# Transpose instruction for x, and six band loads issued by GpSimd, in a two-layer attention and convolution kernel

**Trace summary.** One profiled execution on the slowest core, in us unless ns is written; L12 is line 12 of the kernel. 1 busy time (PEld: TensorE's weight loads), 2 busy tenths in 40 slices (PEclk: granted clock), 3 DMA queues, 4 the chain that ended last, 5 costly groups with the idle time before them and its releaser, 6 DMA issues. The chain is left out here.

```text
span 3045.4 us, 158543 instructions
## 1 busy us (share of the span) xinstructions
PE 2741.9 (90%) x64857; PEld 2486.8 (82%) x64857; DVE 2281.3 (75%) x3787; ACT 1503.3 (49%) x2220; POOL 1716.2 (56%) x2324
## 2 busy tenths in 40 slices
PE   7969999998999998999999899999898999959999
PEld 3368888887888888888888788888888888849998
DVE  8967777776777776777777677777777777738888
ACT  3445555554555555555555455555554555513332
POOL 2046666766776666666667666766666666720000
PEclk9979999999999999999999999999999999979999
DMA  6647777777787777777777777777777777737777
GB/s 230 230 123 227 220 222 220 226 221 215 211 230 223 222 222 213 209 225 218 217 214 228 199 226 224 226 212 220 211 215 211 217 223 216 225 102 218 220 220 199
DMA packets 629672, 650.84 MB, mean 214 GB/s; under 512 B 46560, under 2 KB 461220, under 8 KB 625064
## 3 DMA queue, kind: packets, MB, share of 16 engines
q1 hardware_dynamic: 483496, 569.16, 63.2%
q10 hardware_dynamic: 145664, 73.41, 9.8%
HBM read 188.34 MB, written 152.06 MB: 112 GB/s over the span
## 5 line engine op out<-in xcount | busy, mean ns | idle before, releaser
L764 ACT ACTIVATE v_s<-ps_v 128x768 f16<-128x768 f32 x768 | 621.5, 809 | 861.6 <-PE ps_v L662 853.6
L849 DVE TENSOR_TENSOR v_s<-ps_v,v_s 128x768 f16<-128x768 f32 x768 | 734.5, 956 | 413.6 <-ACT v_s L764 396.5
L696 PE MATMUL ps_y<-band,vt 117*64 117x45 f16 (+1 forms) x40960 | 877.6, 205 | 137.6 <-issue 110.6
L696 PEld LDWEIGHTS ps_y<-band,vt 117*64 117x64 f16 x40960 | 812.3, 117 | 205.7 <-issue 126.9
L662 PE MATMUL ps_v<-wv_h,xn 128*128 128x128 f16 x9216 | 924.7, 222 | 32.9 <-issue 22.3
L905 POOL TENSOR_TENSOR an<-e,ri 128x648 f32<-128x648 f32 x256 | 483.6, 1889 | 653.7 <-issue 337.5
L662 PE MATMUL ps_v<-wv_l,xn 128*128 128x128 f16 x4608 | 830.5, 222 | 9.3 <-issue 9.2
L662 PEld LDWEIGHTS ps_v<-wv_h,xn 128*128 128x128 f16 x9216 | 747.3, 99 | 64.9 <-issue 27.1
L662 PEld LDWEIGHTS ps_v<-wv_l,xn 128*128 128x128 f16 x4608 | 457.5, 99 | 39.7 <-issue 17.6
L918 POOL TENSOR_TENSOR a_s<-an,a_s 128x648 f16<-128x648 f32 x256 | 375.9, 1468 | 92.5 <-ACT a_s L797 90.4
L672 PE MATMUL ps_l<-wq_h,xn 128*128 128x324 f16 x1024 | 305.1, 310 | 30.4 <-issue 15.1
(11 more groups left out here) (199 smaller groups left out, 3051.2 us busy)
## 6 DMA issues: line engine op xcount, KB each, us to landing
vt<-v_s SPq DMA_DIRECT2D x1024, 234.0 KB
a_scratch<-a_s SPq DMA_DIRECT2D x128, 648.0 KB, 6.0
vt<-v_s SPq DMA_DIRECT2D x256, 216.0 KB
band<-a_scratch SPq DMA_DIRECT2D x896, 50.6 KB
band<-a_scratch ACTq DMA_DIRECT2D x768, 50.6 KB
xc<-in_x SPq DMA_DIRECT2D x32, 1024.0 KB, 4.8
x_in<-in_x SPq DMA_DIRECT2D x256, 128.0 KB, 4.3
x_scratch<-x_s ACTq DMA_DIRECT2D x256, 128.0 KB, 4.2
```

Of the source, the lines that this page charges most:

```text
L696: last = pe.matmul(o[:, col:col + hi - lo, r:r + 3], vt[0:KT, slot // 2, t, row, 64 * h:64 * h + 64], win[:, h, l, lo:hi, :], start=tile = ...
L764: act.activation(vp[:, :, :, 0, :], ps_v[(u + g) % 2][:, 0:768].rearrange("p (q h d) -> p q h d", q=3, d=HD), ACT.Copy).then_inc(vhi_done, 1)
L849: dve.tensor_tensor(vp[:, :, :, 1, :], ps_v[(u + g) % 2][:, 0:768].rearrange("p (q h d) -> p q h d", q=3, d=HD), vp[:, :, :, 0, :], ALU.su ...
```

**Starting point.**

| what | before |
|---|---|
| time, median of 3 runs | 3059.39 us (3043.42 to 3063.01) |
| time of the profiled execution | 3047.23 us |
| its span | 3045.4 us |
| PE busy | 2741.9 us (90%) |
| PEld busy (weight loads, overlap PE) | 2486.8 us (82%) |
| DVE busy | 2281.3 us (75%) |
| ACT busy | 1503.3 us (49%) |
| POOL busy | 1716.2 us (56%) |
| value products L662, 128x128 f16, x13824 | 924.7 + 830.5 us busy |
| DMA queues q1 / q10, share of 16 engines | 63.2% / 9.8% |

**Task.**

```
def _csa(x, w_qkv, w_v, w_proj):
    att = jnp.einsum('bhwc,oc->bhwo', x, w_qkv)
    att = att.reshape(B, N, HEADS, K2, K2).transpose(0, 2, 1, 3, 4)
    att = jax.nn.softmax(att * scale, axis=-1)
    ...                                   # patches: the 9 shifted copies of padded x
    v = jnp.einsum('pij,bnpj->bnpi', w_v, v)
    out = jnp.einsum('bhnpq,bhnqd->bhnpd', att, v)
    ...                                   # each of the 9 outputs is added at its shift
    return jnp.einsum('bhwc,oc->bhwo', y, w_proj)
x = x + _L0_conv_ref(_gn(x), L0_conv_w_qkv, L0_conv_w_v, L0_conv_w_proj)
x = x + _L1_conv_ref(_gn(x), L1_conv_gamma, L1_conv_beta, L1_conv_W)
```

**Modification.** The two products with a matrix of zeros and ones that transpose x become the transpose instruction with the same operands. The six band loads of odd j are taken from ScalarE, where they were issued in the odd step, in two parts (4 and 2), and given to GpSimd, which issues all six after the end copies of the even step, one step earlier by its own count. GpSimd waits for the free half and for the written scratch before its square of x1. TensorE waits for two semaphores instead of one.

```diff
-                                last = pe.matmul(ps_m[:, 256 + r * W:256 + (r + 1) * W], x_in[:, slot, r, :],
-                                                 spread[:].rearrange("p j t -> p (j t)")[:, 1:W + 1], start=True, stop=True)
+                                last = pe.transpose(ps_m[:, 256 + r * W:256 + (r + 1) * W], x_in[:, slot, r, :],
+                                                    spread[:].rearrange("p j t -> p (j t)")[:, 1:W + 1])
...
-                                pe.wait_ge(s_ra[slot // 2], 16 * JT * (it + 1))
+                                pe.wait_ge(s_ra[slot // 2], 16 * (JT + 1) // 2 * (it + 1))
+                                pe.wait_ge(s_rp[slot // 2], 16 * (JT // 2) * (it + 1))
...
-                            if u % 2 == 1 and valid(i, u, -2):
-                                after(act, y_done, least(i, s - 4))
-                                load_bands(i, u, slice(0, 4))
...
-                            if u % 2 == 1 and valid(i, u, -2):
-                                load_bands(i, u, slice(4, 6))
...
+                        def load_bands(i, u):
+                            slot, it = place(i, u, -1)
+                            half = slot // 2
+                            av = a_d[half].rearrange("(j t) (q c) -> j q t c", j=JT, q=K2)
+                            for j in range(1, JT, 2):
+                                pool.dma_start(band[K2 * j:K2 * (j + 1), half, :, j:j + 3, :].rearrange("q t m c -> q t (m c)"),
+                                               av[j]).then_inc(s_rp[half], 16)
...
+                                if u % 2 == 0 and valid(i, u, -1):
+                                    pool.wait_ge(y_done, least(i, s - 4))
+                                    pool.wait_ge(s_wa[place(i, u, -1)[0] // 2], 16 * (place(i, u, -1)[1] + 1))
                                 pool.wait_ge(x1_done, s - 5)
...
+                            if u % 2 == 0 and valid(i, u, -1):
+                                if not valid(i, u, -6):
+                                    after(pool, y_done, least(i, s - 4))
+                                    slot, it = place(i, u, -1)
+                                    pool.wait_ge(s_wa[slot // 2], 16 * (it + 1))
+                                load_bands(i, u)
                             if valid(i, u, -6):
                                 pool.tensor_tensor(sum_p, sum_p, x1p, ALU.add).then_inc(sq_done, 1)
```

More of the change, by code:

```diff
@@ L528, in build_kernel @@
                 s_ra = [sem(f"band_loaded{k}", c) for k in range(2)]
+                s_rp = [sem(f"band_by_pool{k}", c) for k in range(2)]
                 s_st = [sem(f"x1_stored{k}", c) for k in range(4)]
@@ L747, in _ @@
                     def _(act):
[L748 to L755, removed]
                         def values_hi(i, u, g):
```

**Outcome.** Slower: a run takes 2.4% more time than it did.

The changed kernel takes 3120.26 us (median of 4 runs, 3112.91 to 3131.28) against 3055.18 us of the kernel before in the same comparison: the ratio is 1.0244, with a 95% interval of 1.0205 to 1.0284. It is slower by 65 us, where 2985 us were forecast.

A forecast was written before the change was run, and what follows sets the result against it. The prediction took TensorE, busy 90% of the span, to bound the stage. From 3059 us it took 70 for the transposes and about 4 for ScalarE, giving 2985 us, with a range of 2930 to 3180 us.

The forecast's parts named there:

- The cost of an issue: On GpSimd, each of the six band-load issues costs up to 0.8 us, so that six fit into its idle time.
- The slack: GpSimd has 3.0 us idle after the even step and some 2 us more before late row ends stop TensorE.
- the band data come neither much earlier nor later: The loads on GpSimd begin about when ScalarE's did, so the arrival of band data hardly moves.
- The transposes: On TensorE, one pass per tile at 0.13 us saves 0.35 us a step, 90 us, of which 70 count.
- the wait for band data as a fixed amount: TensorE's waits for band data, 56.4 us in 2,000 in one group, don't shrink with its work.
- TensorE bounds the stage: TensorE is busy 90% of the span; other engines cost time only where they let it stand.
- The 4 us for ScalarE: Taking the six loads, about 0.45 us each, off ScalarE gains about 4 us, as it has slack.
- The way to the slower side that was named: GpSimd issues of 1.1 us or more make row ends late, about 3,240 us; slower by over 1%: 0.33.

**Why the prediction was wrong.**

The forecast was 2985 us, a gain of about 70 us; measured were 3120.26 us against 3055.18, a loss of 65.

**The main cause.** The six loads, issued by GpSimd, cost about 80 us. With them alone the kernel is as slow as with the whole change, 3118.8 us, a ratio of 1.0244, and with the transposes alone it takes 3032.7 us, a ratio of 0.9973. What they cost is GpSimd's time in a loop that has no slack for it, and TensorE pays for it with waits for the row ends, 94.3 us in 2,000 where it was 1.6 us. With every load left where it was, and GpSimd held for 3.44 us in each pair of steps by additions nobody reads, the kernel took 3065.6 us, 33 us over the transposes alone. The 49 us that are still missing (ratio 1.0244 less 1.0082) fit a further 0.40 us of GpSimd in each pair that only the changed kernel has: its own part of the loop takes 11.21 us on average against 10.81, and 128 x 0.40 = 51 us. Of it 0.16 us come with the two waits that the change puts before the square of x1, and 0.22 us at the issues themselves. This second step is read from the traces; no run tested it.

**The cost of an issue was right.** It was said that an issue may cost GpSimd up to 0.8 us; the trace shows 0.58 us, six in 3.44 us. The two waits that stand before them were put at nothing.

**The slack was wrong, and this step failed.** It was said that GpSimd has 3.0 us idle after the even step and some 2 us more before late row ends stop TensorE, 5 us in all. Idle time there is, 5.1 us a pair before its normalisations:

```profile
L905 POOL TENSOR_TENSOR an<-e,ri 128x648 f32<-128x648 f32 x203 | 383.7, 1890 | 519.3 <-issue 267.5 <-DVE ri L842 136.4 <-DVE ri L833 115.4
```

But it lies in two places, 2.7 us in the part of the pair where the loads were put and 2.4 us in the other, and only the first can take them. After the change, GpSimd's `an` also releases ScalarE's `a_s`; behind it in ScalarE's program stand `carry` and the next `v_s`, behind that VectorE's maximum, exponent and reciprocal, and these release GpSimd's next `an`. The trace shows this loop: GpSimd's own part with the loads, 11.21 us on average and in 93 of 100 pairs with under 0.3 us of idle time at its end, then 8.94 us through ScalarE and VectorE, at whose end GpSimd still waits, 1.9 us on average. That is 20.1 us for a pair that took 19.7 us before. Held 2.98 us, GpSimd cost 7 us in the whole kernel; 0.46 us more cost another 26. The slack was about 3 us, not 5.

**That the band data come neither much earlier nor later held.** Two kernels without GpSimd's running sum of x1, one with the six loads on GpSimd and one with GpSimd held 3.44 us instead, took 3083.6 and 3050.4 us, 25 us apart by their ratios. In the first the profile puts down more of TensorE's waits to band data, 64.2 us in 1,800 against 21.8. But its whole idle time before the first band products of a step is the same, 77.5 and 75.9 us, and the last load of a pair landed 0.71 us after TensorE was ready in the one and 0.72 us in the other. The share of the transfer engines for the same bytes rose from 11.9% (52.66 MB) to 12.7% (52.20 MB). How the 25 us divide between that, the two waits and the issues isn't shown. The Trainium skill, DMA: Bandwidth & Descriptors, section "Issuing engines are not separate DMA queues", says that transfers of all issuing engines end on the same 16 engines, so that issuing from several saves only the time to issue. The traces agree that nothing is gained in the transfer, and here even issuing was dearer, a median of 0.57 us on GpSimd against 0.35 us on ScalarE before.

**The transposes: the number of passes was right, the price of one and its worth were not.** Forecast were one pass for each of the two tiles at 0.13 us, 0.35 us a step off TensorE, and 70 of 90 us as gain. Measured with the transposes alone, the group fell from 138.1 us for 203 steps to 81.1 us for 205, two passes a step at 0.20 us: 0.28 us a step, 73 us in the kernel. The gain was 8 us, because what TensorE waits for is not TensorE's: its idle time rose from 0.83 to 1.02 us a step. Two waits took it, both for transfers. The idle time before the first band products of a step rose from 56.4 to 70.7 us in 2,000, and that of the stops among the others, where TensorE's own instructions come late, from 45.6 to 66.2. With the loads of the values (`vt`) halved, the share of the transfer engines fell from 0.77 to 0.60, these two to 3.9 and 4.5 us in 1,800, and the kernel took 2811.9 us. There the transposes were worth 36 us. The forecast took the wait for band data as a fixed amount beside the work; it grows when the work shrinks. That TensorE bounds the stage, being 90% busy, was thus true only in part: the transfers and TensorE bound it together.

**The 4 us for ScalarE** were put in without a row, and no run shows them.

**The clock took a little.** In 600 to 2,600 us TensorE's granted clock was 0.96 after the change and 0.98 in the kernel before and with the transposes alone. In one place, after a wait of 1.44 us for the row ends, the granted clock was 0.59 from 1508.5 to 1511.5 us, for the most part the lower of its two levels, and the value products took up to 0.31 us each instead of 0.22; after two other waits of the same length (1469.8 and 1567.8 us) the first took 0.23. TensorE was busy 8.80 us a step (1751.6 us for 199) against 8.74 with the transposes alone, 0.06 x 256 = 15 us of the 82. Its idle time, 1.25 us a step against 1.02, is 0.23 x 256 = 60 us.

**The way to the slower side that was named was the right one in kind.** It put the loss on late row ends at 1.1 us or more an issue. The late row ends came, 94.3 us of waits in 2,000, at 0.58 us an issue, since the slack was smaller. Its price does not add up: 3059 us and 205 us of waits are 3,264 us, and no term says how it came to 3,240. It also lay outside the range that was given.

**What to carry to other kernels.**

Before work goes to an engine with idle time, follow what that engine releases around a whole turn of the loop, through the program order of each engine behind it, and count only the idle time that stands in the part of the loop where the work is put. A gap after one step, or the sum of all gaps, is not slack. A wait for a transfer that stands beside a busy engine isn't a fixed amount: if the transfers set the pace as well, work taken off the engine comes back as waiting, and halving one transfer shows that in one run. Work that nobody reads, of the exact length, tells the time of an issue from the way of a transfer. Check in the trace that the length was met, waits ahead of the moved work included: close to a threshold 0.46 us in a pair were worth 26 us. And before a longer wait for data is believed, compare the whole idle time at that place: its parts can change their name and not their sum.

**What the runs showed of the hardware.**

TensorE's "issue" stops among the band products of 117x45 are its own instructions coming late. With the transposes alone there were 68 of them over 0.2 us in 600 to 2,600 us. Every one ended 1.2 to 1.7 us (median 1.45) after a packet of the instruction queue (q8) had ended, though such a packet comes only every 5 us. In the kernel before this queue moved 8.14 MB in 497 packets, 16.4 KB each. The Trainium skill, Advanced Engine Details and Errata, section "ISA Cache", states a cache line of 16 KB, 256 instructions; the packet size of the trace agrees. The stops wander through the program by a fixed number of instructions, as they would at the edge of a block. TensorE's timeline with the transposes alone, where x55, x36 and x18 are the band products left behind the stop in three steps:

```profile
1482.47 1.20 PE L696 MATMUL ps_y<-band,vt 117*64 117x45 f16 x55 [0.63 <-issue]
...
1492.81 0.83 PE L696 MATMUL ps_y<-band,vt 117*64 117x45 f16 x36 [1.27 <-issue]
...
1502.08 0.53 PE L696 MATMUL ps_y<-band,vt 117*64 117x45 f16 x18 [0.30 <-issue]
```

From step to step they move 18 or 19 products towards the end of this group. They are 0.30 to 1.27 us long here, and they all but went away in the run with halved loads, where TensorE fetched the same program (66.2 us in 2,000 against 4.5 in 1,800). That the code waits behind the data on the transfer engines fits this; the traces show that it comes late when these are busy (share 0.77 against 0.60), not where it waits.

The issue of a load of 50.6 KB on GpSimd took 570 to 632 ns, median 572, with VectorE 73% busy beside it.
